# Stage ends without semaphore clears, roots inside the program of the statistics, later context products moved behind tiles four to seven

**Trace summary.** How to read it: one execution, slowest core, us unless ns; L and a number is a source line. 1 busy time by engine, 2 the same in 40 slices (tenths; PEclk the granted TensorE clock), 3 DMA queues, 4 the chain that set the end, 5 groups by cost and what they waited for, 6 DMA issues and landing times. The chain is left out here.

```text
span 2519.1 us, 26209 instructions; the slowest of 8 cores (2503.6 to 2519.1 us)
## 1 busy us (share of the span) xinstructions
PE 1875.2 (74%) x8468; PEld 763.1 (30%) x8468; DVE 1860.7 (74%) x2642; ACT 1738.5 (69%) x2635; POOL 432.7 (17%) x484
## 2 busy tenths in 40 slices
PE   7989866666555555558889999997427996996686
PEld 4644311111111010111234343345104355323344
DVE  3963489999999999967799998996883112873415
ACT  3235289999999899979989999892863203463202
POOL 1221240220220223010010100101861003221001
PEclk9989898999999999979999999998557998998898
DMA  6130121111111112122222222210224002314000
GB/s 169 43 104 16 43 49 18 49 42 25 43 42 45 23 42 34 17 42 35 35 35 35 52 39 56 35 23 26 84 74 136 1 0 72 66 27 105 17 0 11
DMA packets 58670, 113.96 MB, mean 45 GB/s; under 512 B 11371, under 2 KB 43179, under 8 KB 53515
## 3 DMA queue, kind: packets, MB, share of 16 engines
q1 hardware_dynamic: 56839, 110.49, 19.0%
q10 hardware_dynamic: 1696, 1.80, 0.3%
HBM read 78.22 MB, written 26.12 MB: 41 GB/s over the span
## 5 line engine op out<-in xcount | busy, mean ns | idle before, releaser
L1081 DVE TENSOR_REDUCE s1r_ntops<-s1m_ps_rows 128x1 f32<-128x1024 f32 x640 | 726.1, 1213 | 16.5 <-PE s1m_ps_rows L1049 16.5
L1102 ACT ACTIVATE s1m_ps_rows<-s1m_ps_rows,s1r_ntops 128x1024 f32<-128x1024 f32 x640 | 697.0, 1089 | 17.6 <-DVE s1r_ntops L1081 17.6
L1049 PE MATMUL s1m_ps_rows<-s1m_mks,s1m_mqs 128*128 128x512 bf16 x1280 | 391.1, 394 | 302.3 <-ACT s1m_ps_rows L1102 300.1
L1450 ACT ACTIVATE s1a_w<-s1a_ps_keys 128x1024 f32<-128x1024 f32 x640 | 593.5, 1129 | 21.7 <-PE s1a_ps_keys L1361 17.0
L1465 DVE TENSOR_SCALAR s1a_wq<-s1a_w 128x1024 bf16<-128x1024 f32 x640 | 435.9, 705 | 74.6 <-ACT s1a_w L1450 72.3
L1361 PE MATMUL s1a_ps_keys<-s_arena 128*128 128x512 bf16 x1280 | 376.3, 387 | 32.4 <-ACT s1a_w L1450 22.4
L1049 PEld LDWEIGHTS s1m_ps_rows<-s1m_mks,s1m_mqs 128*128 128x128 bf16 x1280 | 77.0, 98 | 618.3 <-ACT s1m_ps_rows L1102 600.8
L1375 PE MATMUL s1a_ps_z<-s1a_wq,s1a_vs 128*32 128x512 bf16 x1280 | 128.3, 391 | 33.7 <-DVE s1a_zs L1471 19.5
L1361 PEld LDWEIGHTS s1a_ps_keys<-s_arena 128*128 128x128 bf16 x1280 | 91.3, 98 | 192.8 <-ACT s1a_w L1450 116.2
L1102 ACT ACTIVATION_READ_ACCUMULATOR s1m_ps_rows<-s1m_ps_rows,s1r_ntops 128x1 f32 x640 | 123.4, 193 | 0.0
L2824 DVE TENSOR_REDUCE s2a_halves<-s2a_ps_m 128x1 f32<-128x512 f32 x160 | 99.4, 682 | 31.1 <-PE s2a_ps_m L2686 30.6
(11 more groups left out here) (353 smaller groups left out, 2801.2 us busy)
## 6 DMA issues: line engine op xcount, KB each, us to landing
s_arena<-ints SPq DMA_DIRECT2D x40, 384.0 KB, 12.8
ints<-s1m_stage SPq DMA_DIRECT2D x12, 768.0 KB, 8.2
s1m_mqs<-ints SPq DMA_DIRECT2D x20, 384.0 KB, 5.4
s1m_mks<-ints SPq DMA_DIRECT2D x20, 384.0 KB, 7.0
s1x_X<-in_x_dram SPq DMA_DIRECT2D x4, 1280.0 KB, 16.0
x<-s1x_X SPq DMA_DIRECT2D x4, 1280.0 KB, 10.4
s_arena<-s1a_zs SPq DMA_DIRECT2D x80, 64.0 KB, 5.4
exps<-k1s_e SPq DMA_DIRECT2D x8, 640.0 KB, 3.0
```

The lines of the kernel that those rows point to most:

```text
L1049: last = nc.tensor.matmul(ps[:, q % RING, c * 512:(c + 1) * 512], qs[n % 2][:, h, t * P:(t + 1) * P], ks[n % 2][:, h, c * 512:(c + 1) * 51 ...
L1081: dve.tensor_reduce(ntops[:, m:m + 1], ps[:, place[m] % RING, :], AX_X, ALU.max, negate=True).then_inc(topped, 1)
L1102: act.activation(ps[:, q % RING, :], ps[:, q % RING, :], ACT.Exp, bias=ntops[:, n:n + 1], accum_out=sums[:, n:n + 1]).then_inc(exped, 1)
L1450: act.activation(w[:, n % 4, :], ps_s[:, n % SB, :], ACT.Exp).then_inc(exped, 1)
```

**Starting point.**

| | us |
|---|---|
| time before, median of 3 runs (lowest to highest) | 2517.87 (2515.68 to 2518.39) |
| the profiled execution's own time | 2520.83 |
| its span, slowest of 8 cores (core 1) | 2519.1 |
| spans of the eight cores | 2503.6 to 2519.1 |
| busy PE, DVE, ACT, POOL (share of the span) | 1875.2 (74%), 1860.7 (74%), 1738.5 (69%), 432.7 (17%) |
| granted TensorE clock, mean of the core | 0.926 |
| clearing Blocks, and single clears | 24, and 263 |
| last output store issued | 2513.84 |
| last addition of the second feed forward, start and length | 2449.93, 0.49 |
| first instruction of the last cross attention (POOL memset) | 2454.44 |

**Computes.**

```python
x = L0(x, ctx)                                   # cross attention, 8 heads, three softmaxes over 16 context tokens each
# L1, int8 rounding of q, k, v and of the softmax weights, 20 heads
x = x + attention(layer_norm(x), layer_norm(x), Wq1, Wk1, Wv1, Wo1, bo1)
x = x + attention(layer_norm(x), ctx, Wq2, Wk2, Wv2, Wo2, bo2)
x = x + geglu_ff(layer_norm(x), W1, b1, W2, b2)
# L2, float32, 20 heads
x = attn(ln(x), ln(x), q1, k1, v1, o1) + x
x = attn(ln(x), ctx, q2, k2, v2, o2) + x
x = geglu_ff(ln(x)) + x
x = x + attn(x, ctx, Wq, Wk, Wv, Wo)             # L3

def layer_norm(x, g, b, eps=1e-05):
    mu, var = mean(x, -1), variance(x, -1)
    return (x - mu) * rsqrt(var + eps) * g + b
def geglu_ff(h):
    a, g = split(h @ W1 + b1)
    return a * gelu(g) @ W2 + b2
```

**Patch.**

- `Stage.__exit__` has no Block any more: the semaphores are put on a list. They are cleared on GpSimd in two programs, that of the first self attention (s1a) and that of the second (s2a), and given back after those stages. Those of later stages are not cleared.
- `prepare_norm` is gone. `Roots` appends the square root and the reciprocal to the program that makes the statistics, with a square root of a constant ahead of the wait for them. It is used in l0, k1a, f1, s2a and k2.
- In the feed forward the bias `b2` is added to `X` on GpSimd as soon as a tile is normalised, and no longer to the sum; the statistics of a tile come behind the addition of the next one; in f2, which no layer norm follows, they are left out.
- In k1a the later context's products are split in four pairs of parts, one pair behind each of the steps 4 to 7 of the loop; their copies follow in steps 6 and 8.

The diff, cut to its core:

```diff
@@ -98,18 +98,47 @@
     def sem(self, name):
-        s = self.ctx.enter_context(self.nc.semaphore(f"{self.name}_{name}"))
-        self.sems.append(s)
+        held = ExitStack()
+        s = held.enter_context(self.nc.semaphore(f"{self.name}_{name}"))
+        self.sems.append((held, s))
         return s
     def __exit__(self, *e):
-        if e[0] is None:
-            with self.nc.Block() as block:
-                @block.gpsimd
-                def _(pool):
-                    for s in self.sems:
-                        pool.sem_clear(s)
+        self.nc.spent.extend(self.sems)
         return self.ctx.__exit__(*e)
+
+
+def clear_spent(nc, pool):
+
+    while nc.spent:
+        held, s = nc.spent.pop()
+        pool.sem_clear(s)
+        nc.cleared.append(held)
+
+
+def release_cleared(nc):
+
+    while nc.cleared:
+        nc.cleared.pop().close()
+
+
+class Roots:
+
+
+    def __init__(self, nc, st, count):
+        self.nc, self.count = nc, count
+        self.known, self.rooted = st.sem("r_known"), st.sem("r_rooted")
+
+    def scalar_step(self, act):
+        nc, n = self.nc, self.count
+        act.activation(nc.table[:], nc.eps[:], ACT.Sqrt)
+        act.wait_ge(self.known, n)
+        act.activation(nc.rstd[:, 0:n], nc.meanvar[:, 0:n, 1], ACT.Sqrt, bias=nc.eps[:]).then_inc(self.rooted, 1)
+
+    def vector_step(self, dve):
+        nc, n = self.nc, self.count
+        dve.wait_ge(self.rooted, 1)
+        dve.reciprocal(nc.rstd[:, 0:n], nc.rstd[:, 0:n])
@@ -425,8 +456,9 @@
                 dve.wait_ge(biased, n + 3)
-                layer_stats(nc, dve, n, stat_made)
+                layer_stats(nc, dve, n, stat_made, roots.known)
             pipeline(NT, [(weigh, 1), (centre, 0), (add, 4), (stat, 5)])
+            roots.vector_step(dve)
@@ -435,25 +467,11 @@
-def layer_stats(nc, dve, n, stat_made):
+def layer_stats(nc, dve, n, stat_made, known):
...
     dve.wait_ge(stat_made, n + 1)
-    dve.bn_aggr(nc.meanvar[:, n, :], nc.stats[:, n, :])
-
-
-def prepare_norm(nc, st, count):
-
-    rooted = st.sem("rooted")
-    with nc.Block() as block:
-        @block.scalar
-        def _(act):
-            act.activation(nc.rstd[:, 0:count], nc.meanvar[:, 0:count, 1], ACT.Sqrt, bias=nc.eps[:]).then_inc(rooted, 1)
-
-        @block.vector
-        def _(dve):
-            dve.wait_ge(rooted, 1)
-            dve.reciprocal(nc.rstd[:, 0:count], nc.rstd[:, 0:count])
+    dve.bn_aggr(nc.meanvar[:, n, :], nc.stats[:, n, :]).then_inc(known, 1)
@@ -1301,6 +1319,7 @@
             gather(0)
+            clear_spent(nc, pool)
             pool.wait_ge(w_loaded, all_w)
@@ -1600,7 +1619,6 @@
             with Stage(nc, "s1q") as st:
-                prepare_norm(nc, st, NT)
                 project_qk(nc, st, weights, qk, vall, absmax[:], scratch["x"])
@@ -1620,6 +1638,7 @@
             attend(nc, A, st, Pd, Cd, vq.rearrange("p (b t h d) -> p b h t d", b=B, t=TB, h=H), scratch["x"], q2, cross.absmax, zscale, kblk)
+            release_cleared(nc)
         cross.weights(q2, kblk, scratch["exps"])
@@ -1786,6 +1805,8 @@
             sweep(act, affine, gelus)
+            if roots:
+                roots.scalar_step(act)
@@ -1818,22 +1839,26 @@
                     dve.wait_ge(biased, n + 1)
-                    dve.tensor_tensor(summed_x[:, i % 2, :], ps_o[:, i % 2, 0:D], nc.X[:, ds(n, 1), :].rearrange("p o d -> p (o d)"),
-                                      ALU.add).then_inc(added, 1)
-                for i in range(CT):
-                    dve.wait_ge(biased, CT * c + i + 3)
-                    layer_stats(nc, dve, CT * c + i, stat_made)
+                    dve.tensor_tensor(nc.X[:, n, :], ps_o[:, i % 2, 0:D], nc.X[:, n, :], ALU.add).then_inc(added, 1)
+                    if i:
+                        stat(n - 1)
+                stat(CT * c + CT - 1)
+
+            def stat(n):
+                if roots:
+                    dve.wait_ge(added, n + 3)
+                    layer_stats(nc, dve, n, stat_made, roots.known)
             dve.wait_ge(loaded, total)
             sweep(dve, normalise, gate, add)
+            if roots:
+                roots.vector_step(dve)
...
         def _(pool):
-            pool.sem_inc(biased, 2)
             pool.wait_ge(loaded, total)
-
-            def bias(n, k, j):
-                add_bias(nc, pool, n, j, summed_x, b2, added, biased)
-            pipeline(tiles, [(bias, 0)])
+            for n in range(tiles):
+                pool.wait_ge(normed, n + 1)
+                pool.tensor_tensor(nc.X[:, n, :], nc.X[:, n, :], b2[:], ALU.add).then_inc(biased, 1)
@@ -1961,22 +1986,23 @@
-    def products(self, pe):
-        pe.wait_ge(self.loaded, self.total)
-        pe.wait_ge(self.filled, 4)
-        for i in range(2):
-            bank = self.ps[:, i, :]
-            for m in range(3):
-                context_keys(self.nc, bank[:, m * CK:(m + 1) * CK], self.w[i][0], m, CK)
+    def products(self, pe, part):
+        if part == 0:
+            pe.wait_ge(self.loaded, self.total)
+            pe.wait_ge(self.filled, 4)
+        i, m = divmod(part, 4)
+        bank = self.ps[:, i, :]
+        if m < 3:
+            context_keys(self.nc, bank[:, m * CK:(m + 1) * CK], self.w[i][0], m, CK)
+        else:
             context_values(self.nc, bank[:, 3 * CK:3 * CK + D], self.w[i][1], 0).then_inc(self.made, 1)
-    def copies(self, act):
+    def copies(self, act, i):
         kT, v = self.nc.context.kT, self.nc.context.v
-        for i in range(2):
-            act.wait_ge(self.made, i + 1)
-            act.activation(kT[i + 1][:, 0:2, :], self.ps[:, i, 0:2 * CK].rearrange("p (c k) -> p c k", c=2), ACT.Copy)
-            act.activation(kT[i + 1][0:64, 2, :], self.ps[0:64, i, 2 * CK:3 * CK], ACT.Copy)
-            act.activation(v[i + 1][:, 0, :], self.ps[:, i, 3 * CK:3 * CK + D], ACT.Copy).then_inc(self.copied, 1)
+        act.wait_ge(self.made, i + 1)
+        act.activation(kT[i + 1][:, 0:2, :], self.ps[:, i, 0:2 * CK].rearrange("p (c k) -> p c k", c=2), ACT.Copy)
+        act.activation(kT[i + 1][0:64, 2, :], self.ps[0:64, i, 2 * CK:3 * CK], ACT.Copy)
+        act.activation(v[i + 1][:, 0, :], self.ps[:, i, 3 * CK:3 * CK + D], ACT.Copy).then_inc(self.copied, 1)
@@ -2452,12 +2484,16 @@
             pv, wo = tail.tensor_steps(pe, p_ready)
-            pipeline(TB, [(turn, 1), (pv, 2), (wo, 3)])
+
+            def later_products(n, k, j):
+                if n < TB // 2:
+                    later.products(pe, 2 * n)
+                    later.products(pe, 2 * n + 1)
+            pipeline(TB, [(turn, 1), (pv, 2), (wo, 3), (later_products, 4)])
...
             act.sem_inc(copied, 2)
-            later.copies(act)
@@ -2465,7 +2501,12 @@
                 act.activation(tail.eT[:, j], ps_p[:, j, 0:HK].rearrange("p (a q) -> p a q", a=NPAIR), ACT.Copy).then_inc(copied, 1)
-            pipeline(TB, [(tail.scalar_step(act), 3), (copy, 1)])
+
+            def later_copies(n, k, j):
+                if n in (1, 3):
+                    later.copies(act, n // 2)
+            pipeline(TB, [(tail.scalar_step(act), 3), (copy, 1), (later_copies, 5)])
+            roots.scalar_step(act)
@@ -2865,10 +2909,12 @@
                     stat(n - 3)
+            roots.vector_step(dve)
...
+    nc.spent, nc.cleared = [], []
     with ExitStack() as ctx:
@@ -2912,13 +2957,13 @@
                     with Stage(nc, "k2") as st:
-                        prepare_norm(nc, st, NO)
                         cross_attention(nc, st, cross_weights, nc.context.kT[1], nc.context.v[1], following=inner_weights)
                     with Stage(nc, "f2") as st:
-                        prepare_norm(nc, st, NO)
-                        feed_forward(nc, st, inner_weights, ACT.Gelu, NO, last_weights)
+                        feed_forward(nc, st, inner_weights, ACT.Gelu, NO, last_weights, normalised_next=False)
                 with Stage(nc, "k3") as st:
                     cross_attention(nc, st, last_weights, nc.context.kT[2], nc.context.v[2], out)
+        for held, _ in nc.spent:
+            held.close()
 def kernel(**inputs):
```

More of the change, by code:

```diff
@@ L188, in layer0 @@
          "turn_copied", "outed", "added", "biased", "stat_made"))
+    roots = Roots(nc, st, NT)
     names = ["w_k", "w_k_dis", "w_v", "w_v_dis"]
@@ L1684, in load, with feed_forward @@
             sp.dma_start(self.w2[:, c:c + n, :], w2[c * P:(c + n) * P].rearrange("(c p) n -> p c n", p=P)).then_inc(self.loaded, 16)
-def feed_forward(nc, st, weights, gelu, tiles, following=None):
+def feed_forward(nc, st, weights, gelu, tiles, following=None, normalised_next=True):
     NI = FF // P
@@ L1696, in feed_forward @@
     hT, act_g, inner = st.sb("hT", [P, 2, 3, W]), st.sb("act_g", [P, 2, W]), st.sb("inner", [P, 2, NI, W])
-    summed_x = st.sb("summed_x", [P, 2, D])
+    roots = Roots(nc, st, tiles) if normalised_next else None
     ps_t, ps_a, ps_g, ps_o = st.ps("ps_t", [P, 2, 512]), st.ps("ps_a", [P, 2, 512]), st.ps("ps_g", [P, 2, 512]), st.ps("ps_o", [P, 2, 512])
```

(15 more changed lines are left out.)

**Predicted.** No single engine was taken to bound the kernel where the change acts; all wait at stage ends. Clears and meetings 20, roots 9, feed forward 3.5 and context products 2 us sum to 34.5 us: 2483 us, range 2473 to 2494 us.

**Outcome.** Run time went down by 1.6%.

| | before | after |
|---|---|---|
| time, median (us) | 2517.87 | 2476.2 |
| lowest to highest | 2515.68 to 2518.39 | 2474.04 to 2479.23 |
| span of the profiled execution, slowest core | 2519.1 | 2472.7 |
| spans of the eight cores | 2503.6 to 2519.1 | 2464.1 to 2472.7 |
| mean granted TensorE clock, by core | 0.925 to 0.930 | 0.932 to 0.936 |

The ratio is 0.9837, with a 95% interval of 0.9826 to 0.9849: the kernel is 41.7 us faster by the medians, 41.0 us by the ratio.

A forecast was written before the change was run, and what follows sets the result against it.

The forecast's parts named there:

- idle time between the stages comes off the span nearly whole: At each stage end all engines wait for the last one, so nearly every microsecond removed there shortens the span.
- Clears and meetings: At stage ends: 263 clears of 0.044 us (11.6 us) and 24 meetings of about 0.45 us (11 us); 20 us taken.
- the 171 clears that are left: Later clears go to GpSimd, busy 17% of the span, where it waits anyway; no separate size.
- Roots: Five places between statistics and reciprocal: hidden table load and one meeting less, 1.8 us each beside the clears, 9 us.
- a load that is done while ScalarE waits: At the roots, the 1.28 us table load will be done while ScalarE waits for the statistics.
- Feed forward: f2 ends 2.4 us earlier without its statistics; in f1 two of four passes leave the tail, 1.2 us; together 3.5 us.
- Context products: TensorE's products ahead of its tiles: tiles start 9 us earlier, but most is paid back; 2 us taken.
- the products cost the same time inside the loop: Context products moved inside the loop, where TensorE has little slack, take as long as before; part of the 2 us term.
- The other half of the step: Context products: tiles start 9 us earlier, but their output weights arrive only near 1891 us; part of the 2 us term.
- The granted clock at the start of the feed forwards: Earlier starts could keep the granted clock up at the start of the feed forwards, giving some us more.
- The way to the other side: Long attention stages: TensorE, resting less, gets less clock, costing over 35 us; kernel ends at 2526 us; chance of slower 0.03.

**Why the prediction was right, and where it missed.**

The forecast was 2483 us (2473 to 2494 us), by taking 34.5 us from the time before. The kernel took 2476.2 us, 41.7 us less than the 2517.87 us before. The main cause was as forecast: the Blocks that only clear semaphores at the 24 stage ends. With them put back alone the kernel took 2501.5 us, 25.3 us more than the changed one, some 60% of the whole gain. That idle time between the stages comes off the span nearly whole held too: 37.0 us of the 44.2 us by which the cores' spans fell. The forecast was 7 us too high, and 6.5 us of it are one term, the clears and meetings. Point by point ("between the stages" is the idle time from the last instruction of a stage to the first of the next, added up over the kernel, the median of eight cores; it fell from 81.9 to 44.9 us):

- **Clears and meetings, forecast 20 us (22 us by the rows, 2 us taken off for what might be hidden): 26.5 us between the stages.** This is the term that was mis-sized most. It took the recorded 0.044 us as the cost of a clear. The clears follow each other every 0.071 us, with a pause of 0.38 us once in a row of 26: these 26 cover 2.1 us, and a gap between two stages grew by 2.07 us when they were put back. A meeting of the engines was set too dear, 0.45 us, and is 0.33 to 0.37 us: 24 empty Blocks put back added 8.8 us between the stages. The two errors have one source, since the meeting was worked out from a gap of 3.1 us for four Blocks after taking off 28 clears at too low a price; at 0.071 us each the same gap would have given 0.28 us. The 2 us for hidden clears were not there: 268 clears cost 17.7 us, 0.066 us each, and no stage end hid more than a few of its own. What the prediction said of the 171 clears that are left held: GpSimd makes them inside the two self attentions, and these stages are no longer for it (670.0 and 166.9 us, before 671.4 and 168.0 us).
- **Roots, forecast 9 us: 8.0 us between the stages.** With the roots put back as programs of their own, each place had 1.28 us of table load and about 0.3 us of meeting more. The prediction laid it on a load that is done while ScalarE waits, and that is what the trace shows, 3.5 us ahead of the last statistic. But the square root of a constant that the diff adds for it does nothing: without it the kernel took 2475.03 us, and the load ran just as early. In one program the load of a root's table went ahead of the wait in front of the root at all five places; with the root in a program of its own it came only behind that program's start.
- **Feed forward, forecast 3.5 us: 3.65 us between the stages.** With the old tail put back, 1.19 us came back in the first feed forward and 2.41 us in the second, as the durations of the statistics said. By the time of the whole kernel (2477.9 us, 1.7 us more) this alone would not stand out of the noise.
- **Context products, forecast 2 us: 2.5 us by the length of the stage that holds them, the rounded cross attention, with the products put back ahead of its tiles (54.2 against 51.7 us), in part for another reason.** The size is 1 to 4 us: this stage has 53.2 and 54.2 us in the two kernels with the products ahead and 50.5 to 52.4 us in the six with split ones. The step "the products cost the same time inside the loop" was wrong. Ahead of the tiles, behind a rest of 12 to 17 us, they took 7.0 to 9.5 us at a mean granted clock of 0.71 to 0.50 (median of the cores 8.7 us); inside they took 5.2 us, at 1.00. But the low clock has moved to the first tiles, whose first 8 us have a mean clock of 0.60 where it was 0.97. The other half of the step held: the tiles start 6.6 us earlier (18.4 us after the stage begins, not 25.0), wait there for the last load of the output projection, and lose 4.4 us of this by the end of the loop.
- **The rest.** The four parts make 40.7 us against 44.2 us between the medians of the cores' spans (2511.95 and 2467.75 us). Put back one by one, the three parts between the stages make 38.2 us, where all together made 37.0 us; so what is not accounted for lies inside the stages, some 3.6 us. That is no more than scatter: with only empty Blocks put back the stages had 2273.2 us, and with Blocks and clears 2267.6 us (2269.1 us in the changed kernel, l0 left out).
- **The granted clock at the start of the feed forwards,** which the prediction named as a possible gain, did rise. In their first 6 us it was 0.50 on every core before, and 0.50 again on every core with the clears put back; in the changed kernel it is 0.59 in the first and 0.68 in the second (medians). It gave nothing in sum: over the cores of all kernels, those above 0.62 have a second feed forward of 78.0 us against 79.3 us for those at 0.50, but a first one of 147.4 us against 146.3 us.
- **The way to the other side,** that TensorE is granted less clock after shorter rests and the kernel gets slower, didn't come: the mean granted clock went from 0.925 to 0.930 up to 0.932 to 0.936.

The trace of the kernel before agrees with the Trainium skill, page "ScalarE: Activation LUTs", section "What ACT_TABLE_LOAD costs", that a load takes about 1283 ns: all five ahead of the roots are 1283 ns. The same section adds a DRAIN of about 1380 ns for each switch to another set of functions; in the kernel before the root starts 0.02 us after the load has ended (2369.34 to 2369.36 us), so at these places a switch costs 1.28 us, and the measurement decides. The section "Step-by-step: what each stage is for" of that page says that the compiler places the load right before its ACTIVATE. In the order of instructions that fits. In time it doesn't keep them together: in the kernel without the square root of a constant, the wait for the statistics holds back the root alone, and 2.41 us of idle time lie between the two.

**What to carry to other kernels.**

Count the ends of programs, and price one from its gap, not from the records in it: here an empty one costs 0.33 to 0.37 us, each single clear in it 0.07 to 0.08 us, and it is paid by all engines at once, so 24 of them with their clears were 1% of a kernel in which the busiest engine works 74% of the time. Put a function whose table has to be loaded (here the square root) into the program that makes its input: the load then hid behind the wait at all five places. Look at the granted clock before moving work: the same products cost up to 9.5 us behind a rest and 5.2 us between others. But what then stands first behind the rest pays in their place, as the first tiles did here.

**What the runs showed that was not expected.**

- A semaphore clear is recorded with 44 ns, but they start every 71 ns (22 of them in 1.5 us), and with the pauses 26 take 80 to 84 ns each. What the pauses are no run shows.
- A table load runs ahead of the wait that precedes its function in the same program (2325.15 us for a root at 2328.84 us), with no hint needed. After the start of a program it waits for that start, however long ScalarE has idled (3.96 us).
- The spans of the cores went over 15.5 us in the profiled execution before and 8.6 us after, but this is chance: the four executions of the changed kernel have 7.1 to 14.0 us, those of the kernel before 8.6 to 19.5 us.
